# Swapping which pair of heads stays in PSUM: VectorE weighs the first pair of a step, GpSimd the second

## The edit

The pairs swap roles. The first pair's exponential stays in PSUM and is weighed by VectorE as soon as that exponential is done; the second pair's exponential goes to SBUF and GpSimd weighs it there. So the first pair's tile is now free when VectorE has weighed, and the second pair's when ScalarE has taken its exponential.

```diff
             def score(b, g, s, t):
-                tile = big_slot(exp_done, n * 2 + 1) if t == 0 else big_slot(probs_ready[1], n + 1)
+                tile = big_slot(probs_ready[0], n + 1) if t == 0 else big_slot(exp_done, n * 2 + 2)
...
             def exps(b, g, s):
-                    out = probs[:, slot, 0, :, :].rearrange("p h n -> p (h n)") if t == 0 else tile[:, :]
+                    out = probs[:, slot, 1, :, :].rearrange("p h n -> p (h n)") if t == 1 else tile[:, :]
...
             def weigh(b, g, s):                      # VectorE
-                dve.wait_ge(exp_done, n * 2 + 2)
-                dve.tensor_tensor(probs[:, p_slot(s), 1, :, :], big_slot()[:, :].rearrange("p (h n) -> p h n", n=HALF),
+                dve.wait_ge(exp_done, n * 2 + 1)
+                dve.tensor_tensor(probs[:, p_slot(s), 0, :, :], big_slot()[:, :].rearrange("p (h n) -> p h n", n=HALF),
...
-                                  ).then_inc(probs_ready[1], 1)
+                                  ).then_inc(probs_ready[0], 1)
...
             def phase(b, g, first, last):            # VectorE
+                    weigh(b, g, s)
                     skip_big(1)
-                    weigh(b, g, s)
...
             def weigh(b, g, s):                      # GpSimd
-                pool.wait_ge(exp_done, n * 2 + 1)
-                pr = probs[:, p_slot(s), 0, :, :]
+                pool.wait_ge(exp_done, n * 2 + 2)
+                pr = probs[:, p_slot(s), 1, :, :]
...
-                                   ALU.mult).then_inc(probs_ready[0], 1)
+                                   ALU.mult).then_inc(probs_ready[1], 1)
```

## The program it belongs to

```python
scores = jnp.einsum('bihd,bjhd->bhij', Q, K) / jnp.sqrt(jnp.float32(hd))
soul_bias = a[:, :, None] + c[:, None, :] + b_g
scores = scores + (soul_bias + jnp.log(adjacency + EPS))[:, None, :, :]
attn = jax.nn.softmax(scores, axis=-1)
out = jnp.einsum('bhij,bjhd->bihd', attn, V).reshape(B, N, D)
return out + x
```

## The kernel as it stood

| what | before |
|---|---|
| time, median of 3 runs | 5959.51 us |
| profiled execution, own time | 5968.08 us |
| profiled execution, span | 5966.3 us |
| TensorE matmul busy | 5251.9 us (88%) |
| VectorE busy | 3800.3 us (64%) |
| ScalarE busy | 2483.9 us (42%) |
| GpSimd busy | 2621.7 us (44%) |
| mean granted TensorE clock | 0.915 |

### Its profile

The page is one execution under the profiler, slowest core; times in us unless marked ns, Lnnn a source line. Parts: engine busy times, 40 slices in busy tenths (PEclk is TensorE's granted clock), DMA queues, the critical chain, the costliest instruction groups (busy, mean ns, idle before and its releaser), DMA issues. The chain is left out here.

```text
span 5966.3 us, 78415 instructions
## 1 busy us (share of the span) xinstructions
PE 5251.9 (88%) x25344; PEld 2663.5 (45%) x25344; DVE 3800.3 (64%) x5502; ACT 2483.9 (42%) x2944; POOL 2621.7 (44%) x1363
## 2 busy tenths in 40 slices
PE   6989888889888887899999999788879989999997
PEld 3444444444444534444444444377734444344433
DVE  5756464646565533767676676477667767776774
ACT  2534343443435251344444444455514444444444
POOL 1424242433334261456555565500024655555556
PEclk7999999999999997899999999889969999898988
DMA  4223131312222112223323233233232232323230
GB/s 123 70 64 83 52 88 40 88 58 70 73 58 76 52 42 62 71 74 93 91 61 88 77 90 85 66 110 110 92 96 63 76 86 71 85 61 89 72 90 28
DMA packets 333027, 450.52 MB, mean 76 GB/s; under 512 B 62322, under 2 KB 226546, under 8 KB 332618
## 3 DMA queue, kind: packets, MB, share of 16 engines
q1 hardware_dynamic: 332618, 445.17, 26.8%
HBM read 222.89 MB, written 68.52 MB: 49 GB/s over the span
## 5 line engine op out<-in xcount | busy, mean ns | idle before, releaser
L1344 POOL TENSOR_TENSOR L_probs<-L_probs,L_edge_t 128x1024 f32<-128x1024 f32 x768 | 1876.7, 2444 | 2268.2 <-ACT L_probs L919 2257.8
L1096 DVE TENSOR_REDUCE L_max_part<-L_small 128x1 f32<-128x512 f32 x2880 | 1870.6, 685 | 1131.3 <-PE L_small L623 1098.5
L623 PE MATMUL L_small<-L_k_stack,L_q_stack 96*128 96x512 f32 (+1 forms) x2880 | 1318.2, 506 | 209.6 <-DVE L_max_part L1096 156.1
L919 ACT ACTIVATE L_probs<-L_big 128x1024 f32<-128x1024 f32 x768 | 786.8, 1024 | 1474.0 <-PE L_big L654 1473.4
L1141 DVE TENSOR_TENSOR L_probs<-L_big,L_edge_t 128x1024 f32<-128x1024 f32 x768 | 937.4, 1221 | 396.0 <-ACT L_big L919 389.7
L654 PE MATMUL L_big<-L_q_stack,L_k_stack 98*128 98x512 f32 (+1 forms) x3072 | 1002.1, 439 | 126.8 <-DVE L_probs L1141 66.4
L623 PEld LDWEIGHTS L_small<-L_k_stack,L_q_stack 96*128 96x128 f32 (+1 forms) x2880 | 543.2, 198 | 1073.9 <-DVE L_max_part L1096 635.3
L670 PE MATMUL L_pv<-L_probs,L_v 128*32 128x512 f32 x6144 | 897.3, 659 | 0.4
L676 PE MATMUL L_rowsum<-L_probs,ones 128*32 128x512 f32 x6144 | 855.7, 631 | 0.0
L919 ACT ACTIVATE L_big<-L_big 128x1024 f32<-128x1024 f32 x768 | 782.0, 1018 | 34.2 <-PE L_big L654 33.4
L654 PEld LDWEIGHTS L_big<-L_q_stack,L_k_stack 98*128 98x128 f32 (+1 forms) x3072 | 588.3, 204 | 437.4 <-DVE L_probs L1141 161.6
(11 more groups left out here) (128 smaller groups left out, 4540.7 us busy)
## 6 DMA issues: line engine op xcount, KB each, us to landing
L_edge_t<-adj_turned SPq DMA_DIRECT2D x256, 256.0 KB, 5.1
L_q_stack<-L_split_hi SPq DMA_DIRECT2D x384, 128.0 KB, 2.3
L_k_stack<-L_split_hi SPq DMA_DIRECT2D x384, 128.0 KB, 2.4
L_adj<-in_adj SPq DMA_DIRECT2D x128, 256.0 KB, 3.0
adj_turned<-L_edge_t SPq DMA_DIRECT2D x128, 256.0 KB, 2.1
L_adj<-in_adj SPq DMA_DIRECT2D x64, 512.0 KB, 3.6
L_q_stack<-L_split_lo SPq DMA_DIRECT2D x192, 128.0 KB, 2.4
L_k_stack<-L_split_lo SPq DMA_DIRECT2D x192, 128.0 KB, 2.4
```

The costliest lines, as they stand in the source:

```text
L623: pe.matmul(tile[:, :], qs[g][0:k_max, h, c * P:(c + 1) * P], ks[g][0:k_max, h, mh * HALF:(mh + 1) * HALF], start=True, stop=True).then_in ...
L919: act.activation(out, tile[:, :], ACT.Exp).then_inc(exp_done, 1)
L1096: dve.tensor_reduce(max_part[:, h * NC + c, mh:mh + 1], tile[:, :], AX.X, ALU.max).then_inc(max_taken, 1)
L1344: pool.tensor_tensor(pr, pr, et[:, mc, None, nh * HALF:(nh + 1) * HALF].to_broadcast([P, 2, HALF]), ALU.mult).then_inc(probs_ready[0], 1)
```

## Measured

The kernel now needs 0.81% more time.

| what | before | after |
|---|---|---|
| time, median of 5 runs | 5961.18 us (5959.28 to 5965.66) | 6016.48 us (5991.29 to 6023.15) |
| profiled execution, own time | 5968.08 us | 6023.15 us |
| profiled execution, span | 5966.3 us | 6021.4 us |
| TensorE matmul busy | 5251.9 us | 5251.1 us |
| VectorE busy | 3800.3 us | 3846.0 us |

The change made the kernel slower: the ratio of the runs is 1.0081, with a 95% interval of 1.0059 to 1.0103, which is 35 to 61 us; the medians are 55 us apart. TensorE does the same work in the same busy time, so over the whole kernel the loss is idle time of TensorE. The profiled execution after is the slowest of its five runs, so what is read from its trace is at the upper end of the loss; the profiled one before is 7 us above its median.

A forecast was written before the change was run, and what follows sets the result against it. TensorE and VectorE were taken as almost in balance, with TensorE's 66.4 us wait for the weighing on the path. A saving of 15 to 19 us against losses of 12 and 8 us gave plus 3 us: 5963 us, between 5930 and 5995.

The forecast's parts named there:

- Steady steps: Full step of L1: VectorE's weighing ends at 3454.77, just before the scores' weight load at 3454.82, so it still fits.
- GpSimd's later end: End of some 20 phases: GpSimd's weighing, now behind the second exponential, may hold the last attend about 0.4 us, 8 us.
- A saving of 15 to 19 us in L0: 38 waits in L0: weighing 0.9 us sooner, needed 0.5 us sooner, saving about 0.4 to 0.5 us each.
- 12 us for waits behind VectorE's maxima: The other 75 waits: each grows up to 0.5 us, at most 38 us, about a third expected to remain.
- The other side: Clearly slower: VectorE's lateness holds the first pair in all 75 steps, nothing absorbs it, 5990 us; slower by over 0.2%: 0.30.

## Afterwards

### Why the prediction was wrong

The forecast was 5963 us, no change that matters, from a sum of three terms near zero; 6016.48 us were measured, 55 us more than before. The main cause, in L1 and L3, is that the PSUM tile which VectorE frees late is now the one that TensorE needs first. With the roles swapped in L1 and L3 alone the kernel took 5993.4 us, 32.5 us more than before, and in the kernel with all roles swapped TensorE's waits for VectorE's weighing in L1 and L3 were 90.6 us in place of 24.0. Swapping in L0 as well adds 23 us; there the cause is for the most part that GpSimd's later weighing holds up VectorE's edge factor, the operation that computes the factors of 128 keys and 512 queries.

**Steady steps: right.** It was argued that a full step has no loss, as the weighing ends just before the next scores' weights are loaded. The period stayed at about 4.2 us, with 0.18 us to spare.

**GpSimd's later end: right, its size in part by luck.** 8 us were put down for the last product of some 20 phases waiting 0.4 us for GpSimd. TensorE's matmuls had no such wait before; after, it is 7.5 us, in 11 waits of up to 0.8 us.

**A saving of 15 to 19 us in L0: wrong in sign.** The step reasoned that ScalarE is late there, so a weighing that is ready one exponential sooner shortens TensorE's wait. L0 grew by 24 us instead, and the wait up to 2080 us from 33.3 to 57.8 us. What the step left out is VectorE's edge factor between two weighings: two SBUF operands, 128 by 512, 684 ns at the median. With GpSimd's weighing moved one exponential later it runs into it and takes up to 2.76 us, mean 1267 ns against 823. With an edge factor of one operand in the swapped kernel, none took over 689 ns, L0's first phases (of the two of each graph) went back to their length before (654.3 to 631.0 us, 631.8 before), and the kernel took 5994.3 us. The kernel without the swap gains from that too (5948.4 us), so by the difference of the two the swap's cost in L0 falls from 24.0 to 10.4 us, not to zero; the remaining 10.4 us lie in L0's second phases and were not traced to one cause.

The Trainium skill, "SBUF — State Buffer", section "Who interferes with whom", says that a VectorE instruction with two SBUF inputs contends with a GpSimd instruction that reads SBUF. It calls the port pair that the two engines share an exclusive lock, and says, of VectorE's two-port modes, that whoever issues first has the pair for its whole instruction while the other blocks fully. The trace agrees: the edge factor ended 0.54 us behind a GpSimd weighing of 2.34 us that had begun 0.24 us ahead of it. VectorE's weighing, with one operand in PSUM, never took over 1226 ns in 768 executions after the change.

**12 us for waits behind VectorE's maxima: the mechanism right, the size far off.** The step took the 75 waits behind 2080 us as those outside L0 (15 of them, 9.1 us, were still L0's), let each grow by up to 0.5 us, and expected that a later wait takes up two thirds. In L1 and L3 they went from 24.0 us in 60 waits to 62.3 us in 130. Counting only steps that already waited missed those that had just escaped: the first pair needs the tile sooner, so steps which had no wait got one, above all the steps 1, 2 and 15 of a phase. The step also left out the other users of the same tiles: the query projection for the next graph, in step 12, and the closing product now wait for the weighing, 28.3 us in L1 and L3. The shorter wait for the maxima at the end of a phase (87.8 to 60.9 us in the whole kernel) took up 27 us of all this. With this one wait added to the kernel before (first pairs, query projection and closing product only behind VectorE's weighing, no role swapped) the kernel took 6024.0 us, 63 us more, and TensorE's waits stood in front of the same operations, so it is enough to slow L1 and L3. It costs more than the swap does there; that VectorE in that kernel still waits for the second exponential (390.7 us) may be why, which was not tried.

**The other side was named, at 5990 us, and judged too unlikely.** It was VectorE's lateness holding the first pair in all 75 steps with nothing to absorb it, 30 us. That this is near the 32.5 us of L1 and L3 is luck, since there were more waits and more users of the tiles, and some of it was absorbed; L0's loss was not in it.

### What to carry to other kernels

When two tiles of a ring change roles, list every later user of each tile, in the order in which the in-order engine meets them, and ask which of them had work of its own to do while it waited for the slower reader; steps that just escaped a wait count as much as those that show one. An operand that is ready sooner is worth nothing where its engine is held by a queue ahead of it: VectorE's wait for the exponential fell by 106 us and the kernel lost 55 us. When GpSimd's work moves in time, look for VectorE operations on SBUF alone in the place where it lands; a single one in front of a result that TensorE waits for took 2.64 us in place of 0.68 here, within a wait of 4.00 us. And when waits are counted by a stretch of time, check that the stretch ends where the layer does.

### What was not expected of the hardware

An operation of VectorE that is held up by GpSimd is recorded as a longer busy time, not as a wait: 2.64 us for an edge factor that takes 0.68 us, so a mean above the median (823 against 683 ns already before the change) is the sign to look for. The floor of the edges in L3, a maximum with a constant on one SBUF operand, was held up too: before the change, behind a GpSimd weighing that had begun 0.08 us ahead, it took 2.54 us in place of 0.42. The Trainium skill, "SBUF — State Buffer", section "Who interferes with whom", says that this kind of operation, tensor_scalar, can enter a mode that uses the shared ports; the row agrees. The maximum over one element, a tensor_reduce also with one SBUF operand, was put in the edge factor's place in the swapped kernel and was not held up in 128 executions (664 to 689 ns). That agrees with the statement in the same section of the Trainium skill that a tensor_reduce never contends on this chip.
